# Zeros and residual loads in rows of 4 KB, zeros issued ahead of the projections

## The diff under test

The zeros are written from a tile of 128 x 2048 bfloat16 (in the upper part of rB, later the q tiles of the second half), two slots of 1,024 values by each partition in one row of 4 KB, 10 DMAs in place of 38, and no longer wait for v. VectorE waits for them before it writes the q tile that takes their place (n = 24). The residual comes two tiles to a DMA, in rows of 4 KB in place of 2 KB, in four buffers for the first half of the tokens and two for the second. The old tile zt stays for the overflow path. The loads of x and weights on GpSimd's queue, which convert, are the same.

```diff
--- before.py
+++ after.py
@@ -274,6 +274,7 @@
     t1 = [msl(1024), msl(1536)]
     t2 = [msl(2048), msl(2560)]
     t3 = [msl(3072), msl(3584)]
+    zrow = hv(rB)[:, 12288:14336]
     KB = [2, 4, 0, 6] + [2 * (s % 3) for s in range(4, 16)]
 
     def xs(b, jc, s):
@@ -300,8 +301,20 @@
         return slot[f"C{th}"][:, h * 512:(h + 1) * 512]
 
 
-    xr = [[rA[:, 12288 + i * 512:12288 + (i + 1) * 512] for i in range(4)],
-          [msl(1024 + i * 512) for i in range(4)]]
+    NXR = (4, 2)
+
+    def xr2(th, i):
+        if th:
+            return msl(1024 + (i % 2) * 1024, 1024)
+        return rA[:, 10240 + (i % 4) * 1024:10240 + (i % 4 + 1) * 1024]
+
+    def xr(th, oc):
+        return xr2(th, oc // 2)[:, (oc % 2) * 512:(oc % 2) * 512 + 512]
+
+    def xr_in(th, oc):
+        i = oc // 2
+        return s_xr[i % NXR[th]], 32 * th + 16 * (i // NXR[th] + 1)
+
     S1 = [rA[:, 14336:15360], msl(4096, 1024)]
     S2 = [rA[:, 15360:15872], msl(5120)]
     sqt = [msl(3072), msl(3584)]
@@ -1208,7 +1221,8 @@
         e.memset(wc3[:, :, 8:16], 10.0).then_inc(s_ini, 1)
         e.wait_ge(s_ini, 2)
         e.memset(wc3[:, :, 16:17], 1.0).then_inc(s_ini, 1)
-        e.memset(zt[:], 0.0).then_inc(s_ini, 1)
+        e.memset(zt[:], 0.0)
+        e.memset(zrow, 0.0).then_inc(s_ini, 1)
         e.memset(ones4d, 1.0).then_inc(s_ini, 1)
 
 
@@ -1281,6 +1295,8 @@
             ts(e, t2[i], bank[n % 3][:], bqs[:, f:f + 1], 0.0, ALU.add,
                ALU.min).then_inc(s_qm, 1)
             e.wait_ge(s_qx, n + 1)
+            if n == 24:
+                e.wait_ge(s_zero, 16 * -(-MAIN // 256))
             tt(e, sq(th, f), t1[i], t3[i], ALU.add).then_inc(s_sq, 1)
             if (n, 1) in HEAD_AT:
                 head(HEAD_AT[n, 1])
@@ -1327,8 +1343,8 @@
             if (32 + n, 0) in HEAD_AT:
                 head(16 + HEAD_AT[32 + n, 0])
             e.wait_ge(s_w, n + 1)
-            e.wait_ge(s_xr[oc % 4], 16 * (n // 4 + 1))
-            tt(e, y1(th, oc), bank[n % 3][:], xr[th][oc % 4],
+            e.wait_ge(*xr_in(th, oc))
+            tt(e, y1(th, oc), bank[n % 3][:], xr(th, oc),
                ALU.add).then_inc(s_y, 1)
             if n == 0:
                 rden(1)
@@ -1828,7 +1844,7 @@
         ring(RING[3:6])
 
         e.wait_ge(s_flag, 1)
-        e.wait_ge(s_zero, 16 * 2 * -(-MAIN // 128))
+        e.wait_ge(s_zero, 16 * -(-MAIN // 256))
         reg = e.value_load(flg[0:1, 0:1])
         with e.If(reg > 0):
             n = n_cast
@@ -1907,23 +1923,24 @@
         e.wait_ge(XB[0][3][0], XB[0][3][1])
         e.dma_start(sml[:], sml_t.ap()).then_inc(s_sml, 16)
         e.dma_start(sel, sel_h.ap()).then_inc(s_sel, 16)
-        e.wait_ge(s_v, 16)
         e.wait_ge(s_ini, 4)
-        for r0 in range(0, MAIN, 128):
-            for a in (0, 512):
-                e.dma_start(xg.ap()[r0:r0 + 128, a:a + 512], zt[:]).then_inc(s_zero, 16)
-        for n in range(32):
-            th, oc = n // 16, n % 16
-            if n == 0:
+        for r0 in range(0, MAIN, 256):
+            n = min(256, MAIN - r0) // 2
+            e.dma_start(xg.ap()[r0:r0 + 2 * n, :].rearrange("(r a) c -> r (a c)", a=2),
+                        zrow[0:n, :]).then_inc(s_zero, 16)
+        for j in range(16):
+            th, i = j // 8, j % 8
+            if j == 0:
                 e.wait_ge(s_q, 28)
-            elif n == 16:
+            elif j == 8:
                 e.wait_ge(s_sq, 32)
-            if n >= 4:
-                e.wait_ge(s_y, n - 3)
-            e.dma_start(xr[th][oc % 4],
-                        x4.ap()[th, oc // 4, (oc % 4) // 2, :,
-                                (oc % 2) * 512:(oc % 2) * 512 + 512]
-                        ).then_inc(s_xr[oc % 4], 16)
+            if i >= NXR[th]:
+                e.wait_ge(s_y, 16 * th + 2 * (i - NXR[th]) + 2)
+            elif th:
+                e.wait_ge(s_y, 2 * i + 10)
+            e.dma_start(xr2(th, i),
+                        x4.ap()[th, i // 2, i % 2]
+                        ).then_inc(s_xr[i % NXR[th]], 16)
         e.wait_ge(s_hn, 32)
         e.dma_start(rws, rw32.ap()).then_inc(s_rws, 16)
 
```

## The computation

```python
x = layernorm(x + attn(x))          # sq = elu(x Wq)+1, sk = elu(x Wk)+1, kv = sk^T (x Wv)
                                    # attn = (sq kv / (sq . sum(sk))) Wo
h = x @ down_w                      # 2048 -> 1024
topv, topi = top_k(softmax(x @ router_w - cost), 2); gate = softmax(topv)
moe = sum over the 2 chosen experts of gate * (gelu(gelu(h) @ w1) @ w2)
moe = moe + 0.1 * (gelu(gelu(h) @ shared_w1) @ shared_w2)
x = layernorm(x + moe @ up_w + gelu(x) @ core_w)
```

## Baseline

| | |
|---|---|
| median of 3 runs | 1146.18 us (1146.11 to 1164.27) |
| profiled execution, slowest core | span 1143.1 us (cores 1130.7 to 1143.1) |
| TensorE busy | 1043.7 us, 91% |
| VectorE busy | 426.3 us, 37% |
| ScalarE busy | 279.1 us, 24% |
| DMA, GpSimd's queue | 77,824 packets, 163.60 MB, 89.3% of 16 engines |
| DMA, SyncE's queue | 20,786 packets, 38.25 MB, 11.1% |
| chain that ended last | TensorE 65%, DMA 22%, issue 5%, VectorE 3% |

### Profiler output for the unedited kernel

How to read it: one execution, slowest core, us unless ns; L and a number is a source line. 1 busy time by engine, 2 the same in 40 slices (tenths; PEclk the granted TensorE clock), 3 DMA queues, 4 the chain that set the end, 5 groups by cost and what they waited for, 6 DMA issues and landing times.

```text
span 1143.1 us, 19460 instructions; the slowest of 8 cores (1130.7 to 1143.1 us)
## 1 busy us (share of the span) xinstructions
PE 1043.7 (91%) x7106; PEld 584.0 (51%) x7106; DVE 426.3 (37%) x677; ACT 279.1 (24%) x488; POOL 231.4 (20%) x324
## 2 busy tenths in 40 slices
PE   4899999999999989899889969988999998896996
PEld 1344444333434434446668746644657777653442
DVE  0243343645667885204531211221122221122486
ACT  0110033343232334345521101111111111112225
POOL 8010130102001121432213212211222222225000
PEclk9899999999999999999999989999999998998998
DMA  9999999999999999999999999999999999999916
GB/s 137 170 174 165 148 190 133 131 126 157 163 151 135 199 165 130 194 208 167 164 186 161 164 190 164 211 167 205 200 199 226 199 209 220 222 203 290 188 56 244
DMA packets 98710, 203.19 MB, mean 178 GB/s; under 512 B 7537, under 2 KB 12401, under 8 KB 98610
## 3 DMA queue, kind: packets, MB, share of 16 engines
q0 software_dynamic: 77824, 163.60, 89.3%
q1 hardware_dynamic: 20786, 38.25, 11.1%
HBM read 308.51 MB, written 44.30 MB: 309 GB/s over the span
## 4 chain that ended last, share of the span: by engine, by line
PE 65%; DMA 22%; issue 5%; DVE 3%; ACT 2%; POOL 1%; another core or an unknown queue 1%; ACTq 0%; DVEq 0%; POOLq 0%; SPq 0%
PE bk L155 63%; DMA rC<-wts 8%; DMA rE<-wts 5%; DMA rD<-wts 3%; DMA rS<-wts 3%; DMA rA<-x 2%; DMA ms<-x 2%; DVE rA L163 1%; PE bk L849 1%; ACT rB L159 1%; PE bk L777 1%; ACT ms L159 0%; DVE ms L163 0%; DVE rA L1492 0%
## 5 line engine op out<-in xcount | busy, mean ns | idle before, releaser
L159 ACT ACTIVATE rC<-bk,sml 128x192 bf16<-128x192 f32 (+3 forms) x160 | 76.8, 481 | 380.2 <-PE bk L155 378.8
L155 PE MATMUL bk<-rC 128*128 128x512 bf16 (+5 forms) x928 | 155.6, 325 | 10.9 <-DMA rC<-wts 9.2
L155 PE MATMUL bk<-rD,rB 128*128 128x128 bf16 x2048 | 122.3, 222 | 11.5 <-DMA rD<-wts 9.5
L155 PEld LDWEIGHTS bk<-rD,rB 128*128 128x128 bf16 x2048 | 119.1, 100 | 17.4 <-issue 16.0
L155 PEld LDWEIGHTS bk<-rC 128*128 128x128 bf16 (+1 forms) x928 | 87.3, 99 | 73.5 <-issue 24.6
L163 DVE TENSOR_TENSOR rA<-rA,bk 128x512 f32<-128x512 f32 x64 | 43.9, 687 | 180.1 <-PE bk L155 179.6
L155 PE MATMUL bk<-rE,rC 128*128 128x512 bf16 (+1 forms) x424 | 95.4, 379 | 6.0 <-DMA rE<-wts 2.7
L155 PE MATMUL bk<-rC,rE 128*128 128x192 bf16 (+3 forms) x608 | 82.6, 293 | 4.9 <-DMA rE<-wts 4.9
L155 PE MATMUL bk<-rD,rA 128*128 128x512 bf16 x256 | 63.1, 399 | 18.5 <-DMA rA<-x 18.5
L155 PEld LDWEIGHTS bk<-rC,rE 128*128 128x128 bf16 x608 | 55.5, 98 | 29.0 <-issue 6.6
L155 PEld LDWEIGHTS bk<-rE,rC 128*128 128x128 bf16 (+1 forms) x424 | 41.2, 99 | 56.0 <-issue 11.3
(11 more groups left out here) (153 smaller groups left out, 1259.4 us busy)
## 6 DMA issues: line engine op xcount, KB each, us to landing
rE<-wts POOLq DMA_DIRECT2D x62, 512.0 KB
rC<-wts POOLq DMA_DIRECT2D x62, 512.0 KB, 23.7
rD<-wts POOLq DMA_DIRECT2D x32, 512.0 KB, 28.9
wb<-wts POOLq DMA_DIRECT2D x32, 512.0 KB, 74.8
rS<-wts POOLq DMA_DIRECT2D x30, 512.0 KB, 34.7
rA<-x POOLq DMA_DIRECT2D x16, 512.0 KB, 49.2
yd<-ms SPq DMA_DIRECT2D x16, 512.0 KB, 9.4
out<-rA SPq DMA_DIRECT2D x32, 256.0 KB, 2.6
```

The source lines that it names most:

```text
L155: return e.matmul(o, lt, r, start=a, stop=z, skip_group_check=skip)
L159: return e.activation(o, i, f, **kw)
```

## Timing with the edit

The edit cost 1.2% of the run time.

The kernel after takes 1157.75 us (median of 4 runs, 1152.75 to 1163.35) against 1146.14 us: 1.0117 times as long, with an interval of 1.0089 to 1.0144 (the two medians alone give 1.0101). All ratios leave out the executions in a slower state, which every kernel here has now and then, as 1164.27 us of the kernel before. It is slower by 1.2%, where 1142 us were forecast. The profiled execution has a span of 1154.6 us on core 7 (cores 1132.1 to 1154.6).

The account below looks back on a forecast made before the run. The prediction took TensorE to be held only by VectorE's waits in the output projection, with a DMA-paced expert stage behind it starting about 4 us sooner: 1146.2 - 4 = 1142 us, range 1135 to 1148.

Parts of the forecast that it names:

- three tiles of TensorE's pace: Output projection, residual loads: each 512 KB load has 3 x 3.5 = 10.5 us to land, so it should be there.
- 7.9 us: SyncE's queue: landing of its one 512 KB load with 4 KB rows, taken as the guide for the new residual loads.
- the very waits that the prediction wanted gone: Output projection: VectorE's 6.4 us lost to second-half residual loads go, and nearly all of TensorE's 4.6 us with them.
- waits at their own length: Output projection: TensorE's 4.6 us in three waits go, nearly all, counted as about 4 us off the end.
- The way to slower that was named: Second-half residual, two buffers: landing in 18.3 us, a pair takes 10.9 us, six pairs cost 23 us: 1169 us.
- nobody waits for them: Zeros on SyncE's queue: no waiter before or after, apart from a VectorE guard long satisfied by then.
- their gain does not travel: DMA time freed by the zeros: landing is 10.9 us around 490 us, backlog gone there; nothing counted.
- the cost of the first half's larger loads: Residual loads, no separate first-half term: 32 of 256 KB become 16 of 512 KB; landing under 10.5 us costs nothing.

## Review

### Why the prediction was wrong

The change had three parts: the zeros in longer rows and earlier, and the residual loads doubled in size and row length, with four buffers in the first half of the tokens and two in the second. The forecast was 1142 us, 4 us faster; the kernel took 1157.75 us, 1.0117 times the time before.

**The main cause.** Most of the loss comes from the second half of the residual, by the moment at which its third pair of tiles is issued. With two buffers of two tiles, that load waits until tile 17 is added, at 354.87 us; VectorE wants tile 20 at 361.4 us, and the load takes 12.2 us. VectorE stops for 5.7 us (5.2 to 7.5 over the cores). With the second half alone put back to four buffers of one tile the kernel took 1.0014 times the time before; with the large loads kept and the third pair given a third place, so that it and the two pairs behind it were issued earlier, 1.0017.

**The step that failed.** The prediction gave each residual load three tiles of TensorE's pace, 3 x 3.5 = 10.5 us, and set it against 7.9 us, the landing of the one 512 KB load of that queue. The issue does not go by TensorE's pace but by VectorE's add of tile 17. That add comes behind the statistics of the first norm, at 354.17 us, some 3.7 us after TensorE finished the tile, while TensorE, at its 3.5 us a tile, finishes tile 20 at about 360.8 us, and VectorE has caught up by then. So 6.6 us are left from tile 17's add to the need of tile 20, not 10.5. In the kernel before, tile 20's load was issued one tile earlier, at 346.91 us, ahead of the long reciprocal, and so had 15.2 us; tile 21's, behind tile 17, was late there too, by 2.46 us, which is one of the very waits that the prediction wanted gone. Moving the issue of every even tile's load from tile 20 on one tile later in the old kernel, with the old small loads, brought the stop to the same place (5.1 to 6.8 us), and the kernel took 1.0035 times the time before.

**Landing times.** The prediction's 7.9 us came from a load at 23 us; the loads of the change needed more (median 9.2 us between 350 and 400 us on core 7), and the one behind the norm took 12.2 us. The bound would have failed with either: 7.9 us is more than 6.6.

**The clock.** The prediction took waits at their own length. TensorE's idle at the end of the phase, 2.23 and 3.28 us, is followed by a granted clock of 0.50 between 404 and 408 us and 0.80 until 412 us. The kernel before had 0.40 and 3.29 us there and a clock of 0.73 between 404 and 408 us (same core). Without the stop (the zeros alone, same core) one wait of 1.22 us is left, and the clock is 1.00 from 396 to 416 us: TensorE's waits do shrink when VectorE's stop goes, but not to nothing. The stretch from the reciprocal of the first norm to the first scatter was 121.9 us after and 114.4 us with the second half put back, 7.5 us for a stop of some 6 us on VectorE.

**The way to slower that was named.** The prediction also named a slower outcome, 1169 us. It had the right place, two buffers in place of four, and the wrong price: six pairs, each paced by a landing of 18.3 us, 23 us in all. One pair stops for 5.7 us and the later ones for 1.6 and 0.5 us.

**The zeros.** It was argued that nobody waits for them and that their gain does not travel. The first holds. The second missed in the stretch from the reciprocal to the first scatter, which the zeros alone shortened from 117.1 to 114.5 us, with the residual's loads landing in 11.5 us in place of 13.0; in the time it missed at the edge of the noise, 0.9976 (0.9952 to 1.0000). The argument was that landing falls to 10.9 us at 490 us, so that the backlog is gone there; it overlooked the waits ahead of 490 us.

**Bigger transfers.** The Trainium skill ("DMA: Bandwidth & Descriptors", Bandwidth) advises to batch DMAs to 1 MiB or more. No run here has 1 MiB; going from 128 KB and 256 KB to 512 KB, the trace agrees as to the engines, 9.8% of them for SyncE's queue in place of 11.1%. The time went the other way, because the larger pieces in the same space left fewer of them to be ahead with.

**The sum.** Zeros -0.24%; from there to the second half put back, +0.38%, which is the first half (alone, 1.0023); from there to the kernel after, +1.03%: together 1.17%. Of the second half's 11.8 us (1.03% of 1146), 7.5 us lie in the stretch up to the first scatter. The other 4 us are no more than the two intervals allow for noise (0.4% of 1146 is 4.6 us), and where they arise is open.

**The first half.** The prediction put the cost of the first half's larger loads at nothing. They have one, and the slowest core understates it. By the mean of the eight cores, against the kernel before on the same chip, the kernel with the first half's change alone took 5.4 us more, though its stretch was 2.0 us shorter. With the second half put back it took 2.9 us more and with the third place 3.1 us more, though both stretches were 2.6 to 2.7 us shorter. So these three lie 5.6 to 7.4 us above what their stretch says, and the residual alone, with both halves, 6.5 us. The zeros alone (0.9 us less) and the later issue in the old kernel (4.9 us more) lie 1.7 and 1.8 us above it. Some 4 to 6 us therefore seem to go with the first half, outside the stretch (an estimate from these differences; each stretch is from one execution). They would explain why the kernel is no faster than before even without the stop (1.0014 and 1.0017). What makes them is open: behind the scatter the profiled cores differ by more than that from each other (1132.1 to 1154.6 us in after).

### What to carry to other kernels

Count the time that a load has from its issue to its first use in the timeline, tile by tile, above all behind a long piece of work of the engine that frees the buffer. Such a piece delays the issue, but not the need of a tile three places on, so the lead is shorter than the average rate of the stage says. Doubling a transfer in the same space halves the number of buffers and takes away a tile of lead; if that tile was the one issued ahead of the long piece, the gain in packets does not pay for it, as here. One more place, with the earlier issues that it allowed, was enough here to end the stop, and a region that will later hold the result can be that place.

### What was not expected of the hardware

Between 475 and 500 us TensorE's transposes of routed rows show gaps that nothing in the profile ends. The waits of TensorE between 474 and 516 us on core 7 of after, and then between 474 and 524 us on core 1 with the residual alone:

```profile
PE bk L790 <- issue: 5.0, 6, 1.4
PE bk L155 <- issue: 1.4, 3, 0.7
```

```profile
PE bk L790 <- issue: 11.4, 8, 3.1
```

Before, they are 1.2 to 3.1 us on cores 0 to 3 and none on the others; in after 1.5 to 6.4 us on cores 4 to 7; with the third place, where VectorE's stop is gone, still 7.6 us on core 2. The granted clock falls to 0.50 in them (484 to 488 us on core 7 of after). In seven of the eight kernels profiled, the slowest core is the one with the longest or second longest gaps. That they help to set the time is not shown: with the residual alone, core 0 had 9.3 us of them and a span of 1139.4 us, core 4 none and 1141.5 us. What makes them, and whether the change lengthens them, wasn't found: one profile of each kernel can't tell it from chance.
